# The first attention's opening: order of loads, of weight preparation and of the first two batches

## The edit

The first load of x is cut in two (tiles 0 and 1, then 2 and 3). The last row of Wqkv is loaded as one row ahead of x and repeated over 128 partitions by a matmul with a row of ones into the KV bank. The first half of the weights gets its row subtracted between the statistics and the normalising of batch 0, and its row means from ScalarE's accumulators; each half has its own signals. The first two qk tiles are projected side by side, half by half of the contraction, then the combined weights, then tiles 2 and 3. Batch 1 is transposed before the last vl of batch 0 and written to another buffer (cT0), and ScalarE and VectorE split it before they split v and k of batch 0. The load of bvT moves from ScalarE's queue to SyncE's, behind WvT.

```diff
-        last_row, last_of_v = sb("last_row", [P, 512]), sb("last_of_v", [P, KC])
+        last_row, ones_row, last_of_v = sb("last_row", [1, 512]), sb("ones_row", [1, P]), sb("last_of_v", [P, KC])
...
-        xT, sqT = ahead.xT0, pair("sqT", [P, KC, S])
+        xT_of, sqT = lambda b: ahead.cT0 if b == 1 else ahead.xT0, pair("sqT", [P, KC, S])
...
         for b in range(B + 1):
-            turns += [at for u in range(2) for at in (("qk", b, 2 * u), ("qk", b, 2 * u + 1), ("vl", b, u))] if b < B else []
+            turns += [at for u in range(2) for at in (("qk", b, 2 * u), ("qk", b, 2 * u + 1), ("vl", b, u))] if 1 <= b < B else []
+            turns += [("qk", 0, t) for t in range(N_TILES)] + [("vl", 0, u) for u in range(2)] if b == 0 else []
             turns += [("y", b - 1, u) for u in range(2)] if b >= 1 else []
...
-            load(0)
-            sp.dma_start(last_row[:], row_of(d['Wqkv'][D - 1, 0:512], 512)).then_inc(wqkv_in.of("last_row"), 16)
-            sp.dma_start(stage[:, 0, :], d['Wqkv'][0:P, 0:512]).then_inc(wqkv_in.of("upper"), 16)
-            sp.dma_start(stage[0:P - 16, 1, :], d['Wqkv'][P:D - 16, 0:512]).then_inc(wqkv_in.of("lower"), 16)
-            sp.dma_start(stage[P - 16:P - 1, 1, :], d['Wqkv'][D - 16:D - 1, 0:512]).then_inc(wqkv_in.of("between"), 16)
-            sp.dma_start(stage[P - 1:P, 1, :], d['bqkv'][0:512].rearrange("(a n) -> a n", a=1)).then_inc(wqkv_in.of("bias"), 16)
+            sp.dma_start(last_row[:], d['Wqkv'][D - 1, 0:512].rearrange("(a n) -> a n", a=1)).then_inc(row_in.of(0), 16)
+            for ts, signal_ in ((slice(0, 2), front_loaded), (slice(2, N_TILES), x_loaded[0])):
+                sp.dma_start(x_in[0][:, ts, :], d['x'][0].rearrange("(t p) c -> p t c", p=P)[:, ts, :]).then_inc(signal_.of(0), 16)
+            sp.dma_start(stage[:, 0, :], d['Wqkv'][0:P, 0:512]).then_inc(upper_in.of("upper"), 16)
+            sp.dma_start(stage[0:P - 16, 1, :], d['Wqkv'][P:D - 16, 0:512]).then_inc(lower_in.of("lower"), 16)
+            sp.dma_start(stage[P - 16:P - 1, 1, :], d['Wqkv'][D - 16:D - 1, 0:512]).then_inc(lower_in.of("between"), 16)
+            sp.dma_start(stage[P - 1:P, 1, :], d['bqkv'][0:512].rearrange("(a n) -> a n", a=1)).then_inc(lower_in.of("bias"), 16)
             sp.dma_start(wln32[:], rows('Wln')).then_inc(wln_in.of("in"), 16)
             sp.dma_start(wvT32[:], rows('WvT1')).then_inc(wvT_in.of("in"), 16)
+            sp.dma_start(bvT[:], d['bqkv'][512:768].rearrange("(k p) -> p k", p=P),
+                         allow_slow_non_contiguous=True).then_inc(bvT_in.of("in"), 16)
             sp.dma_start(bln[:], row_of(d['bln'], D)).then_inc(bln_in.of("in"), 16)
             load(1)
             load(2)
...
                     bank = turn(("qk", b, t))
                     for c in range(KC):
-                        w.wait_ge(w_lo, ("qk", c))
-                        for i, (a, ww) in enumerate(split3(xT, Wall)):
+                        for i, (a, ww) in enumerate(split3(xT_of(b), Wall)):
                             m = pe.matmul(bank[:], a[:, c, t * P:(t + 1) * P], ww[:, c, 0:512], start=(c == 0 and i == 0),
                                           stop=(c == KC - 1 and i == 2))
                     m.then_inc(work_pe.of(("qk", b, t)), 1)
...
+            def project_first_qk(*ts):
+                banks = [turn(("qk", 0, t)) for t in ts]
+                for c in range(KC):
+                    w.wait_ge(xT_hi, (0, c))
+                    w.wait_ge(w_lo, ("qk", c))
+                    w.wait_ge(xT_lo, (0, c))
+                    for t, bank in zip(ts, banks):
+                        for i, (a, ww) in enumerate(split3(xT_of(0), Wall)):
+                            m = pe.matmul(bank[:], a[:, c, t * P:(t + 1) * P], ww[:, c, 0:512], start=(c == 0 and i == 0),
+                                          stop=(c == KC - 1 and i == 2))
+                        if c == KC - 1:
+                            m.then_inc(work_pe.of(("qk", 0, t)), 1)
...
-            w.wait_ge(const, "one")
+            w.wait_ge(const, "row")
+            w.wait_ge(row_in, 0)
+            pe.matmul(KV[:], ones_row[:], last_row[:], start=True, stop=True).then_inc(vl_pe.of("row"), 1)
             transpose_x(0)
-            for b in range(B + 1):
+            project_first_qk(0, 1)
+            combine_weights()
+            project_qk(0, 2, 3)
+            project_vl(0, 0)
+            transpose_x(1)
+            project_vl(0, 1)
+            for b in range(1, B + 1):
                 done = b - 1
                 if b < B:
-                    project_qk(b, 0)
-                if b == 0:
-                    combine_weights()
-                if b < B:
-                    project_qk(b, 1)
+                    project_qk(b, 0, 1)
                     project_vl(b, 0)
...
             def transpose_x(b):
-                w.wait_ge(work_pe, ("vl", b - 1, 1) if b >= 1 else None, b >= 1)
+                w.wait_ge(work_pe, ("vl", b - 1, 1) if b >= 2 else None, b >= 2)
                 for c in range(KC):
                     w.wait_ge(xT_pe, (b, c))
-                    act.activation(xT[0][:, c, :], T[c][:], ACT.Copy).then_inc(xT_hi.of((b, c)), 1)
+                    act.activation(xT_of(b)[0][:, c, :], T[c][:], ACT.Copy).then_inc(xT_hi.of((b, c)), 1)
...
-            act.dma_start(bvT[:], d['bqkv'][512:768].rearrange("(k p) -> p k", p=P),
-                          allow_slow_non_contiguous=True).then_inc(bvT_in.of("in"), 16)
             w.wait_ge(ones_set, "power")
             act.activation(warm[:], power[:], ACT.Identity)
-            transpose_x(0)
-            w.wait_ge(w_mean_of, "neg")
             for c in range(KC):
+                if c == 0:
+                    w.wait_ge(w_ready, ("less", 0))
+                    for j in range(2):
+                        js = slice(j * D, (j + 1) * D)
+                        i = act.activation(Wall[0][:, 0, js], stage[:, 0, js], ACT.Identity, scale=-1.0 / D, accum_out=w_mean[:, 0, j:j + 1])
+                    i.then_inc(w_hi.of(("mean", 0)), 1)
+                w.wait_ge((w_hi, w_ready)[c], ("mean", c))
                 for j in range(2):
                     js = slice(j * D, (j + 1) * D)
                     i = act.activation(Wall[0][:, c, js], stage[:, c, js], ACT.Identity, bias=w_mean[:, c, j:j + 1])
                 i.then_inc(w_hi.of(("qk", c)), 1)
+                if c == 0:
+                    transpose_x(0)
             w.wait_ge(wln_in, "in")
             act.activation(Wln[0][:], wln32, ACT.Copy).then_inc(w_hi.of("wln"), 1)
-            w.wait_ge(v_last, "neg")
+            w.wait_ge(w_ready, "last_of_v")
             w.wait_ge(bvT_in, "in")
             for k in range(KC):
                 act.activation(WvT[0][:, k, 0:D - 1], wvT32[:, k, 0:D - 1], ACT.Identity, bias=last_of_v[:, k:k + 1])
             act.activation(WvT[0][:, :, D - 1], bvT[:], ACT.Copy).then_inc(w_hi.of("wvT"), 1)
-            for b in range(B + 1):
+            square(0, 0)
+            w.wait_ge(vl_pe, "weight")
+            act.activation(Wall[0][:, :, 512:768], KV[:].rearrange("p (k n) -> p k n", k=KC), ACT.Copy
+                           ).then_inc(vl_hi.of("weight"), 1)
+            square(0, 1)
+            transpose_x(1)
+            split_v(0, 0)
+            split_v(0, 1)
+            split_k(0, 0)
+            fourth(0, 0)
+            split_k(0, 1)
+            fourth(0, 1)
+            for b in range(1, B + 1):
                 done = b - 1
-                if b == 0:
-                    w.wait_ge(vl_pe, "weight")
-                    act.activation(Wall[0][:, :, 512:768], KV[:].rearrange("p (k n) -> p k n", k=KC), ACT.Copy
-                                   ).then_inc(vl_hi.of("weight"), 1)
                 if b < B:
                     square(b, 0)
                     split_v(b, 0)
+                if done >= 1:
+                    fourth(done, 1)
                 if done >= 0:
-                    fourth(done, 1)
                     w.wait_ge(work_pe, ("y", done - 1, 1) if done >= 1 else None, done >= 1)
...
             def find_mean(b):
-                w.wait_ge(x_loaded[b % X_BUFS] if b < B else x1_back, b % B)
+                w.wait_ge(front_loaded, 0, b == 0)
+                w.wait_ge(x_loaded[b % X_BUFS] if b < B else x1_back, b % B, b >= 1)
                 w.wait_ge(x_norm, b - 1, b >= 1)
                 for t in range(N_TILES):
+                    w.wait_ge(x_loaded[0], 0, b == 0 and t == 2)
                     i = dve.bn_stats(stats[:, t, :], x_of(b)[:, t, :])
                 i.then_inc(x_stats.of(b), 1)
...
             def transpose_x(b):
-                w.wait_ge(work_pe, ("vl", b - 1, 1) if b >= 1 else None, b >= 1)
+                w.wait_ge(work_pe, ("vl", b - 1, 1) if b >= 2 else None, b >= 2)
                 for c in range(KC):
                     w.wait_ge(xT_hi, (b, c))
-                    dve.tensor_tensor(xT[1][:, c, :], T[c][:], f32(xT[0][:, c, :]), op=sub).then_inc(xT_lo.of((b, c)), 1)
```

(72 more changed lines are left out.)

## The program it belongs to

```python
qkv = x @ Wqkv + bqkv                     # x is the layernorm of the input, 8 x 512 x 256
q, k, v = jnp.split(qkv, 3, axis=2)
q = q - q.mean(axis=2, keepdims=True)
k = k - k.mean(axis=2, keepdims=True)
q2 = q * q
k2 = k * k
q2 = _l2norm(q2 / (q2.sum(axis=2, keepdims=True) + EPS_SUM), axis=-1)
k2 = _l2norm(k2 / (k2.sum(axis=2, keepdims=True) + EPS_SUM), axis=-2)
kv = jnp.einsum('bnc,bnd->bcd', k2, v)
t2 = jnp.einsum('bnc,bcd->bnd', q2, kv) / math.sqrt(N)
return (v + t2) @ Wln + bln
```

## Baseline

| | |
|---|---|
| time, median of three runs | 1520.48 us (1518.67 to 1522.3) |
| the profiled execution's own time | 1526.26 us |
| its span in the trace | 1524.5 us |
| PE busy | 1465.6 us, 96% of the span |
| PEld busy | 1235.4 us, 81% |
| DVE busy | 1144.7 us, 75% |
| ACT busy | 1072.7 us, 70% |
| POOL busy | 486.9 us, 32% |
| first attention on TensorE | 10.17 to about 165 us of the span |

### Its profile

How to read it: one execution, slowest core, us unless ns; L and a number is a source line. 1 busy time by engine, 2 the same in 40 slices (tenths; PEclk the granted TensorE clock), 3 DMA queues, 4 the chain that set the end, 5 groups by cost and what they waited for, 6 DMA issues and landing times.

```text
span 1524.5 us, 33547 instructions
## 1 busy us (share of the span) xinstructions
PE 1465.6 (96%) x10859; PEld 1235.4 (81%) x10859; DVE 1144.7 (75%) x3498; ACT 1072.7 (70%) x2712; POOL 486.9 (32%) x401
## 2 busy tenths in 40 slices
PE   5999999999999999999999999997999999999997
PEld 5989767777777777777777777776999999999997
DVE  6888786778778777778777777777988666766663
ACT  5777686676677677667667667676866677676774
POOL 3344100002202203203103103004467664546476
PEclk9999999999999999999999999999999999999999
DMA  4221690280870961951912102046678876777785
GB/s 113 84 98 56 196 263 1 70 224 23 236 197 27 258 171 38 276 142 69 276 39 93 53 1 94 8 145 208 156 181 208 207 175 173 190 186 171 191 197 80
DMA packets 163355, 212.35 MB, mean 139 GB/s; under 512 B 16576, under 2 KB 125424, under 8 KB 163184
## 3 DMA queue, kind: packets, MB, share of 16 engines
q1 hardware_dynamic: 136176, 173.56, 39.7%
q0 software_dynamic: 26736, 36.65, 12.6%
q10 hardware_dynamic: 272, 0.00, 0.0%
HBM read 88.27 MB, written 121.90 MB: 138 GB/s over the span
## 4 chain that ended last, share of the span: by engine, by line
PE 70%; ACT 16%; DVE 8%; issue 3%; DMA 2%; POOL 0%; POOLq 0%; SPq 0%; ACTq 0%; DVEq 0%
PE ex_Y L1992 11%; PE ex_H L1972 10%; ACT xa_prob L1507 8%; PE xa_work L1354 6%; PE xa_work L1425 6%; PE xa_work L1408 6%; PE xa_work L1396 6%; PE xa_S L1384 6%; PE xa_work L1365 4%; ACT xa_probT L1520 4%; PE a_work L578 3%; DVE xa_prob L1650 2%; PE ex_X L1948 2%; PE a_work L656 2%; PE a_work L589 1%
## 5 line engine op out<-in xcount | busy, mean ns | idle before, releaser
L1507 ACT ACTIVATE xa_prob<-xa_prob,xa_nmax 128x512 f32<-128x512 f32 (+3 forms) x512 | 282.7, 558 | 82.8 <-DVE xa_nmax L1637 82.8
L1637 DVE CUSTOM_DVE_ANT_0 xa_prob<-xa_S,ahead_bits 128x512 f32<-128x512 f32 (+3 forms) x512 | 219.3, 484 | 1.7 <-PE xa_S L1384 1.7
L1992 PE MATMUL ex_Y<-experts_w_hi,ex_hT 128*128 x1144 | 216.0, 281 | 2.2 <-DVE ex_hT L2083 1.9
L1972 PE MATMUL ex_H<-ex_xT,ex_w 128*128 128x256 f32 x1536 | 199.3, 286 | 0.6 <-DVE ex_xT L2079 0.4
L1824 POOL DMA_INDIRECT expert_rows<-kept_xn,kept_rows x112 | 113.2, 1011 | 254.9 <-DVE xa_prob L1650 212.7
L1520 ACT ACTIVATE xa_probT<-xa_work 128x512 f32<-128x512 f32 x256 | 139.1, 597 | 77.6 <-PE xa_work L1396 77.1
L1972 PEld LDWEIGHTS ex_H<-ex_xT,ex_w 128*128 128x128 f32 x1536 | 187.8, 191 | 1.0 <-issue 1.0
L1992 PEld LDWEIGHTS ex_Y<-experts_w_hi,ex_hT 128*128 128x128 f32 x1144 | 180.3, 188 | 4.0 <-issue 3.2
L2112 POOL DMA_INDIRECT out<-ex_y,ahead_bits x83 | 150.1, 1808 | 104.7 <-POOLq L2108 33.2
L1396 PE MATMUL xa_work<-ahead_ident,xa_prob 128*128 128x128 f32 x1280 | 157.4, 278 | 18.9 <-DVE xa_prob L1650 17.6
L1650 DVE TENSOR_SCALAR xa_prob<-xa_prob,xa_sums 128x512 f32<-128x512 f32 (+3 forms) x512 | 169.3, 384 | 6.8
(11 more groups left out here) (422 smaller groups left out, 3632.3 us busy)
## 6 DMA issues: line engine op xcount, KB each, us to landing
expert_rows<-xa_room_of_w_hi_and SPq DMA_DIRECT2D x256, 273.0 KB
ahead_ctx<-in_w SPq DMA_DIRECT2D x31, 512.0 KB
ahead_x<-in_w SPq DMA_DIRECT2D x30, 512.0 KB
kept_x<-expert_rows SPq DMA_DIRECT2D x44, 273.0 KB
ex_w_raw<-in_w SPq DMA_DIRECT2D x18, 512.0 KB
experts_w_lo<-in_w SPq DMA_DIRECT2D x6, 1024.0 KB, 5.7
kept_xn<-expert_rows SPq DMA_DIRECT2D x20, 273.0 KB
expert_rows<-xa_room_of_w_hi_and SPq DMA_DIRECT2D x38, 136.5 KB, 7.8
```

Of the source, the lines that this page charges most:

```text
L1507: m = act.activation(part, part, ACT.Exp, bias=nmax[n % 2][:, i, odd:odd + 1], scale=-1.0, accum_out=sums[n % 2][:, i, odd:odd + 1])
L1637: m = dve.tensor_tensor_reduce(prob[n % 2][:, odd, PROB_AT[i]:PROB_AT[i] + width], SB[slot[at]][:, odd, col:col + width], causal[:, S - wi ...
L1972: m = pe.matmul(bank[:, (f % 2) * ROWS:(f % 2 + 1) * ROWS], ww[:, c, f * P:(f + 1) * P], xx[:, c, :], start=(i == 0), stop=(i == len(terms ...
L1992: m = pe.matmul(YB[a][:, 0:D], hh[:, f, a * P:(a + 1) * P], W2[:, bass.ds(own * WE + f * D, D)], start=(i == 0), stop=(i == len(terms) - 1))
```

## Expected

The prediction took the opening as bound by TensorE waiting for VectorE and ScalarE, and nearly all TensorE from 31.53 us on. Batch 1 beginning 4.3 us sooner gave 1520.5 - 4.3 = 1516.2 us, range 1513.5 to 1519.5.

## Timing with the edit

Change in run time: -0.4%.

The changed kernel takes 1515.13 us, the median of seven runs (1513.05 to 1516.41), against 1520.48 before, also the median of seven (1518.67 to 1522.83): a ratio of 0.996, 95% interval 0.995 to 0.997, or 5.35 us less by the medians.

The account below looks back on a forecast made before the run.

Parts of the forecast that it names:

- The first projection: First attention's opening: statistics 0.6, subtraction 0.6, halved reduction 0.6 and half the weights 0.5 save 2.3 us; start 14.88 to about 12.5.
- The start of batch 1: First attention: batch 1 begins at about 27.2 instead of 31.53 us, 4.3 us sooner, with one vl under the xT copies.
- 12.5 + 12.6 gives 25.1: TensorE before batch 1: projection start at 12.5 plus the old gapless stretch of 12.6 us, so that work ends at 25.1.
- the gaps of about 1 us for the normalising and another for the copies: Before batch 1 on TensorE: normalising costs a gap of about 1 us, the xT copies another; batch 1 begins at about 27.2.
- The wait behind batch 1: Norm matmuls wait for ScalarE's postponed v and k splits of batch 0, about 5 us, and come at about 36.7 us.
- the clock's gain: Behind the old idle time the clock, 0.90 before, should be fuller, but the wait for ScalarE absorbs this.
- The end: From the opening to the kernel's end: all 4.3 us saved carry through, 1520.5 to 1516.2 us.

## Looking back

### Why the prediction came out right, and what it mis-sized

The forecast was 1516.2 us, 4.3 us less; the kernel took 1515.13, 5.35 us less (ratio 0.996, interval 0.995 to 0.997). The main cause is that TensorE begins batch 1 at 25.60 instead of 31.53 us, 5.93 us sooner; at the second attention's first long softmax group the lead is still 5.84 us. The 5.93 us are three terms that the stages of the two traces show: 2.84 us from an earlier first projection (14.88 to 12.04), 0.88 us because the same 48 matmuls of batch 0 and the weights ran faster (11.21 to 10.33), and 2.21 us because TensorE no longer stands idle for xT of batch 1 (the stage with the last vl of batch 0, the transposes of batch 1 and the wait, 5.44 to 3.23). The middle term is partly luck: in a kernel with the same loads and the same 48 matmuls in the same order, but batch 1 not turned ahead, they took 11.04 us.

The first projection. The forecast took 2.3 us off by hiding statistics behind the second part of x, moving one subtraction under GpSimd's power, halving the reduction and needing only the first half of the weights, and had it at 12.5; it came at 12.04. The reduction on VectorE went from 1.23 to 0.61 us as read. But the sum kept x at the head of the chain, and the chain changed: the statistics of x now start at 3.89 instead of 5.39 us, VectorE then waits 0.96 us for the first half of the weights, which land at 6.90, and behind it come the subtraction (0.70 us) and ScalarE's row means (0.92), a step that the sum did not have. So 12.5 is near by its total more than by its terms. With the row repeated by the DMA again, placed ahead of x, and nothing else undone, the two halves of x took 4.5 us to land instead of 2.8, the first projection slid to 13.68 us, and the kernel took 1517.32 us. In the old kernel that load stood behind x. How it would have done there with the other new loads was not tried, so why x lands sooner stays open.

The start of batch 1. The mechanism was as forecast: ScalarE squared batch 0 while TensorE waited for xT, and a second buffer with the copies put ahead of the splits ends that. With this order alone, under the old loads and weight preparation, batch 1 began 3.10 us sooner, at 28.43 us, and the kernel took 1517.2 us (the kernel before took 1521.31 beside it; ratio 0.9978, 0.9966 to 0.999). With the new loads, weight preparation and first projection alone it took 1516.0 us (0.9968, 0.9956 to 0.9981). By the first long softmax group of the second attention the two are worth 2.97 and 3.45 us, and both together 5.84, so in the traces little of the gain is counted twice. The medians give 4.11 and 5.31 us against 5.35 for both; their intervals, several microseconds wide, leave open how far the two overlap.

The step that was mis-sized is "12.5 + 12.6 gives 25.1", with the gaps of about 1 us for the normalising and another for the copies that led on to 27.2; batch 1 began 1.6 us before that. The first projection gave 0.5 of it. The 12.6 us from the old trace, kept although a good part of them ran at the lower clock, gave 0.8: that stretch now takes 10.33 us plus one vl of 1.43, 11.8 in all. The rest, put at 2.1 us, took 1.8: the two gaps were only 0.35 and 0.20 us, but the transposes of batch 1, 1.10 us, had no term.

The old kernel's TensorE was idle for 2.77 us before its first projection and for 2.98 before batch 1. Behind the first gap the matmuls of 512 columns started 0.43 us apart, the level of 1.2 GHz, for nearly 6 us; behind the second the clock stood at half:

```profile
31.50:34.20 2.70, 2.67 (x6) 0.50 0.03 9
```

That line is of the kernel before, PE alone (length, busy, granted clock, DMA share, GB/s). The changed kernel's whole stretch behind the same mark:

```profile
25.60:34.20 8.60, 8.16 (x56) 1.00 0.01 3
```

In the first stage the changed kernel too starts at the lower level, behind idle stretches of 4.68 us ahead of its transposes and 1.11 us ahead of its first projection:

```profile
15.59 0.63 PE L596 MATMUL a_work<-a_wall_hi,ahead_xT_hi 128*128 128x512 f32 x1
16.01 0.52 PE L596 MATMUL a_work<-a_wall_hi,ahead_xT_lo 128*128 128x512 f32 x1
```

Its matmuls of 512 columns start 0.43 us apart up to 16.01 us, 4.0 us behind the first projection. With about 0.2 us lost on each of the nine, an estimate from the two spacings, some 1.8 us are left there; no run filled this gap.

Filling the two gaps of the kernel before with throwaway transposes, down to 0.88 and 1.37 us of idle time, and changing nothing else, brought the norm matmuls of batch 0 forward by 1.94 us and the softmax group by 1.71; the median was 1519.15 us, with an interval (ratio 0.9977 to 1.0001) that alone would not settle it. Behind the second gap the changed kernel gets this without extra work, since TensorE idles there for 0.20 us instead of 2.98. The Trainium skill, in "TensorE: Matmul & The Clock Gate", section "Wait — 56ns, not 53.3ns?", has matmuls of 512 columns start 426.7 ns apart at 1.2 GHz and 215.7 at 2.4 GHz; the traces here show 0.43 and 0.23 us, the second a little above the stated figure, and the measured one is used here.

The wait behind batch 1. The forecast had the norm matmuls at 36.7 us, waiting for ScalarE's postponed splits, with the clock's gain absorbed by that wait. They came at 34.21. They did wait for those splits, as forecast, but for 0.45 us only, so the clock's gain was mostly kept: this stretch, 9.38 us before and about 9.5 in the forecast, takes 8.61. It took 8.60 and 8.61 us in the two other kernels that turn batch 1 ahead (the old loads, and the row repeated by DMA).

The end. The forecast took all of the gain through to the end. The trace is ahead by 6.70 us at the norm matmuls but only by 5.73 when batch 2 begins. There ScalarE squares batch 1's second half, then copies xT of batch 2, and VectorE makes the low part last. VectorE in the changed kernel:

```profile
42.65 1.29 DVE L839 TENSOR_TENSOR ahead_xT_lo<-a_T,ahead_xT_hi 128x512 fp32r<-128x512 f32 x2 [2.51 <-ACT ahead_xT_hi L691]
```

TensorE's next matmul in the same kernel:

```profile
44.04 0.47 PE L584 MATMUL a_work<-a_wall_hi,ahead_xT_lo 128*128 128x512 f32 x1 [0.72 <-issue]
```

TensorE's wait of 0.72 us is put down to "issue", but it ends just behind the xT copy that it needs. The wait was also there, 0.75 us, with batch 1 turned ahead under the old loads, 0.76 us with the row repeated by DMA, and 0.29 us with the idle stretches of the old kernel filled; with the new loads alone and in the kernel before it was absent. So it came mostly with turning batch 1 ahead, after which ScalarE reaches the xT copies of batch 2 no earlier than TensorE wants them. No run took this wait away by itself. From batch 2 to the softmax group the lead stays (5.73 and 5.84), and the medians give 5.35, with 4.6 to 7.6 us by the interval. The forecast had 4.3: it took the opening's gain 1.6 us too low and left out the 0.97 us given back behind the norm matmuls, and these two errors partly offset each other. That the total came so near is to that extent luck.

### What to carry to other kernels

A stretch of matmuls read from a trace behind an idle gap contains the price of the lower clock. Where a change removes the gap, price the stretch anew: filling gaps of 2.8 and 3.0 us, with nothing moved, was worth 1.7 to 1.9 us here. A row repeated over the partitions by DMA delays what is queued behind it: with these 256 KB ahead of x, the halves of x took 4.5 instead of 2.8 us to land. TensorE, idle then, repeats the row in 2.04 us that nothing waits for. Look for the next wait one stage behind the one that a reordering removes: part of the gain is given back there.

### What the runs showed of the hardware

Behind eight transposes and an idle stretch of 1.97 us, in the kernel with the new loads but batch 1 not turned ahead, the granted clock read 0.61 from 27.97 to 32.40 us. Behind 0.20 us of idle time, in the changed kernel, it read 1.00.

The granted-clock column reads 1.00 from 14.88 to 20.40 us in the kernel before, while matmuls of 512 columns start 0.43 us apart there. In the opening of these traces the spacing of the matmuls tells the clock, and the column does not.

With the same loads and the same work of TensorE ahead of it, the last matmul at the lower clock's spacing started 4.0 us behind the first projection in the changed kernel and 5.7 us behind it in the kernel with batch 1 not turned ahead, and the same 48 matmuls took 10.33 and 11.04 us.

Four VectorE normalisings of 128x255 take 1.37 us in all at 36.37 us of the changed kernel, but 2.79 us at 20.03, where a GpSimd addition runs:

```profile
20.03 2.79 DVE L831 TENSOR_SCALAR ahead_xn<-a_x,a_ln_mv,a_ln_rstd 128x255 f32<-128x255 f32 x4
19.29 2.41 POOL L1014 TENSOR_TENSOR a_x<-a_x,a_bln 128x1024 f32<-128x1024 f32 x1
```

The four are not slowed evenly. The first, recorded alone, takes 1.83 us and ends 0.16 us behind the end of the addition; the other three take 0.40 us each, and all four take 0.41 at 36.37 us. In the kernel before the first took 2.41 us and ended 0.15 us behind the end of the addition. So VectorE did not share time with GpSimd here but waited until it was done, about 1.4 us of the 2.79. The Trainium skill, in "GPSIMD Engine Reference", section "Specifications", has GpSimd share its SBUF interfaces with VectorE, with contention for some kinds of VectorE instructions; this wait agrees. An addition placed behind the normalising of batch 1 was not tried.
